# Two 16-head attentions: scores from float32r halves on alternating array halves, maxima over 1024 columns, heads unrolled with three operand slots

## The chip, the cores and the metric

One core of one Trainium2 chip runs the whole program. The metric is the device time of one execution in microseconds; lower is better. Of the kernel before, three executions were timed: 2091.22, 2088.09 and 2091.04 us, median 2091.04.

## The reference, cut to what matters

A two-layer model over x of 2048 tokens by 128. Each layer normalises x, computes an attention branch s and a feed-forward branch g, and adds s * g to x. Float32 throughout. The change touches the two 16-head attentions, each with heads of 8 columns over all 2048 tokens:

```python
# layer 0: every key seen by every query
qkv = zn @ w_qkv
scores = jnp.einsum('bhqd,bhkd->bhqk', q, k) / SCALING      # H = 16, HD = 8, SCALING = sqrt(8)
att = jax.nn.softmax(scores, axis=-1)
out = jnp.einsum('bhal,bhlv->bhav', att, v)
...
# layer 1: causal
scores = jnp.einsum('bqhd,bkhd->bhqk', q, k) * SCALE
causal_bias = (1.0 - jnp.tril(jnp.ones((t, t)))) * -10000.0
attn = jax.nn.softmax(scores + causal_bias, axis=-1)
out = jnp.einsum('bhqk,bkhd->bqhd', attn, v)
```

The rest (a two-layer local attention with its feed-forward as layer 0's other branch, a mixture of experts as layer 1's) stays as it is.

## The kernel before, in words

The program is a row of stages, each a block with an instruction stream per engine and a barrier of all engines at its end: load and normalise, `project` (proj0), `attention` (mix0, all keys), gathering of the heads, local attention and feed-forward, gating, `project` (proj1), `attention` (mix1, causal), gathering, experts.

`project` (line 499) makes q and k with their columns on the partitions and splits each value into three bf16 parts that add up to it: ACT rounds the product, DVE subtracts, ACT rounds the rest, DVE subtracts again. SP stores the parts in DRAM (lines 527 to 529), six DMAs of 512 KB.

`attention` (line 150) puts, for every head, all 3x3 combinations of a query part and a key part one below the other: 72 rows of `QS` and `KS`, then zero rows to row 96, then three rows for the negated maximum of each query, also in three bf16 parts, against rows of ones in `KS`. So one bf16 matmul with 96 rows gives the exact scores, and one with 99 rows gives scores less the maximum. All heads have their own columns of `QS` and `KS`; SP loads a head by six DMAs (lines 224, 226), two heads ahead; ACT fills the constant rows by DMA from an input array (line 361).

For each head the work goes through PE in this order, written out by `max_schedule` and `pv_plan`:

- **Maxima.** `max_tile` (line 269): 128 queries stationary, up to 512 keys moving, into one of three slots `ps_max` of a PSUM bank each (matmul at line 284; in mix1 the tile on the diagonal gets a 128x128 bf16 mask matmul, line 289). DVE reduces each tile to one column (line 389). mix0 has 64 tiles a head, mix1 40, of which 16 masked. When a head's tiles are through, DVE folds the parts (line 395), PE transposes the 128x16 result (line 295), DVE splits it in three bf16 parts (lines 401 to 407), and POOL issues three DMAs that lay them into the rows of `QS` (line 258).
- **Exponentials.** `exp_unit` (line 297): 128 keys stationary, up to 512 queries moving, into one of four slots `ps_exp` (line 304; masks in line 308). ACT takes the exponential into `probs` (line 376). mix0 has 64 units a head (16 key blocks of four), mix1 58, of which 16 masked.
- **Values.** `pv` (line 312): for each key block, the value head (32 columns, one of them ones, for the sum) stationary against `probs`, in float32, four chunks of queries in four column groups of the array (line 322), one PSUM bank `ps_out` for the head. At the head's end DVE copies it out (line 412) and POOL copies the next value head (line 250).

While head h goes through exponentials and values, the maxima of head h+1 are interleaved, one tile after most units, a quarter of a head ahead. Before the first head all its maxima run alone, and in the last head there are none. PE waits for a slot by semaphore inside `max_tile` (line 278) and `exp_unit` (line 300), in program order, so what stands behind waits too. Heads 1 to H-3 run in a hardware loop on PE (line 349), with similar loops on the other engines; the slots of a head repeat in a fixed pattern (`turns`, `had_before`):

```python
def head(h, heads_after):
    pe.wait_ge(m_loaded, h * (16 * PARTS) + 16 * PARTS)
    for u in range(NU):
        exp_unit(h, u)
        for heads, k in plan[u]:
            ...max_tile(h + heads, k) or transpose_max(h + 1)
        for b in pv_plan[u]:
            ...pv(h, b) or pv(h - 1, NT + b)
```

Of the kernel before, what the change touches and what calls it, by code (L numbers as in the profile page):

```python
# [9 lines left out]
BF16 = mybir.dt.bfloat16  # L10
ALU = mybir.AluOpType
# [17 lines left out]
ROWS = PARTS * PARTS * HD  # L29
MROW = 96  # L30
KROWS = MROW + PARTS
# [61 lines left out]
def turns(n, slots):  # L93


    order = [i % slots for i in range(n)]
    if n % slots == 1:
        order[-1] = 1
    return order


def had_before(order):

    n = len(order)
    return [max(v for v in range(i - n, i) if order[v % n] == slot) for i, slot in enumerate(order)]


def max_schedule(causal):

    units, mtiles = attention_units(causal), max_tiles(causal)
    ends = lambda w: np.cumsum(w) / np.sum(w)
    unit_end = ends([(TPC - first) * P + 32 for _, _, first in units])
    tile_end = ends([n + 64 for _, _, _, n in mtiles])
    share, turn_lag, _ = PACE[causal]
    ahead = int(np.sum(tile_end <= share))
    stream = [(1, k) for k in range(ahead, len(mtiles))] + [(2, k) for k in range(ahead)]
    plan, last = [], None
    for u, at in enumerate(unit_end):  # L120
        now = []
        while stream:
            heads, k = stream[0]
            if heads - 1 + tile_end[k] > at + share:
                break
            if heads == 2 and (last is None or u < last + 2 * turn_lag):
                break
            now.append(stream.pop(0))
            if now[-1] == (1, len(mtiles) - 1):
                last = u  # L130

        if last is not None and u == last + turn_lag:
            now.append((1, TURN))
        plan.append(now)
    plan[-1] += stream
    return plan, ahead


TURN = -1
MAX_KEYS = 512  # L140
MAX_SLOTS = 3
EXP_SLOTS = 4
PROB_SLOTS = 3

PACE = [(0.25, 3, 4), (0.25, 3, 4)]


def attention(nc, mem, name, causal):  # L150


# [4 lines left out]
    first_head = lambda h: isinstance(h, int) and h == 0  # L157
    blocks = list(dict.fromkeys(kb for kb, _, _ in units))
    group_of = [[u for u, x in enumerate(units) if x[0] == kb] for kb in blocks]
    plan, ahead = max_schedule(causal)  # L160
    slot_of = turns(NU, EXP_SLOTS)
    before = had_before(slot_of)
    mslot_of = turns(NM, MAX_SLOTS)
    mbefore = had_before(mslot_of)
    pslot_of = turns(NT, PROB_SLOTS)
    pbefore = had_before(pslot_of)


    pv_plan, latest = [[] for _ in range(NU)], 2 * NU
    for b in reversed(range(NT)):  # L170
        after = min(c for c in range(b + 1, b + 1 + NT) if pslot_of[c % NT] == pslot_of[b])
        limit = group_of[after % NT][0] + (NU if after >= NT else 0)
        latest = min(group_of[b][-1] + PACE[causal][2], limit, latest)
        pv_plan[latest % NU].insert(0, b - NT if latest >= NU else b)

    last_pv = max(u for u, now in enumerate(pv_plan) if -1 in now)
    early = ahead + sum(heads == 1 for now in plan[:last_pv + 1] for heads, _ in now)

    with stage(nc, name) as (ctx, sem):
# [3 lines left out]

        QS, KS = mem.QS, mem.KS
# [4 lines left out]
        m_rest = sb("m_rest", [NT, P], F32)  # L189
        m_parts = sb("m_parts", [NT, PARTS, P], BF16)  # L190

# [5 lines left out]
        filled_first = sem("filled_first")  # L197
        filled_rest = sem("filled_rest")
        loads = [sem(f"loads{s}") for s in range(2)]
        heads_loaded = sem("heads_loaded")  # L200
# [7 lines left out]
        m_ready = sem("m_ready")  # L208
# [8 lines left out]
        @block.sync  # L217
        def _(sp):
            def load_rows(h, s):

                rows = bass.ds(h * HD, HD)
                for g in range(PARTS):
                    r = slice(g * PARTS * HD, (g + 1) * PARTS * HD)
                    sp.dma_start(QS[r, bass.ds(h * T, T)], mem.q_parts_dram[g:g + 1, rows, :].broadcast_to(
                        [PARTS, HD, T])).then_inc(loads[s], 16)
                    sp.dma_start(KS[r, bass.ds(h * T, T)], mem.k_parts_dram[:, rows, :]).then_inc(loads[s], 16)

            n_dma = 2 * PARTS * 16

            load_rows(0, 0)  # L230
            load_rows(1, 1)
            with sp.Fori(0, H // 2 - 1) as i:
                for s in range(2):

                    sp.wait_ge(loads[s], i * n_dma + n_dma)
                    sp.sem_inc(heads_loaded, 1)  # L236
                    load_rows(i * 2 + (s + 2), s)
            for s in range(2):
                sp.wait_ge(loads[s], n_dma * (H // 2))
                sp.sem_inc(heads_loaded, 1)  # L240

        @block.gpsimd
        def _(pool):
            nc.gpsimd.memset(v_head[:], 0.0).then_inc(v_cleared, 1)
# [3 lines left out]

            def stage(h):
                nc.gpsimd.tensor_copy(v_head[:, :, 0:HD],  # L250
                                      mem.v_tok[:, :, bass.ds(h * HD, HD)]).then_inc(v_staged, 1)
            stage(0)


            def load_max(h):
                pool.wait_ge(m_ready, h + 1)
                for g in range(PARTS):
                    pool.dma_start(  # L258
                        QS[MROW + g:MROW + g + 1, bass.ds(h * T, T)].rearrange("o (i p) -> o i p", p=P),
                        m_parts[:, g, :]).then_inc(m_loaded, 16)  # L260
            load_max(0)
            with pool.Fori(1, H) as h:
                load_max(h)
                pool.wait_ge(pv_done, h * NT)
                stage(h)

        @block.tensor
        def _(pe):
            def max_tile(h, k):
                i, half, key0, n = mtiles[k]  # L270
                if k == 0:
                    if not first_head(h):
                        pe.wait_ge(m_ready, h)
                    pe.wait_ge(heads_loaded, h + 1)
                    if isinstance(h, int) and h < 2:
                        pe.wait_ge(filled_rest if h else filled_first, 48)
                elif mbefore[k] >= 0:
                    pe.wait_ge(max_taken, h * NM + (mbefore[k] + 1))
                out = ps_max[mslot_of[k]]
                last = causal and key0 + n == (i + 1) * P  # L280
                for a in range(0, n, CH):
                    m = min(CH, n - a)
                    masked = last and a + m == n
                    mm = nc.tensor.matmul(out[:, a:a + m],  # L284
                                          QS[0:MROW, bass.ds(h * T + i * P, P)],
                                          KS[0:MROW, bass.ds(h * T + (key0 + a), m)],
                                          start=True, stop=not masked)
                    if masked:
                        mm = nc.tensor.matmul(out[:, n - P:n], mem.ident_bf[:, :], mem.hide_later_keys[:, :],  # L289
                                              start=False, stop=True)  # L290
                mm.then_inc(max_scores, 1)

            def transpose_max(h):
                pe.wait_ge(max_folded, h + 1)
                nc.tensor.transpose(ps_max[0][0:NT, 0:P], neg_max[:, :], mem.ident[:, :]).then_inc(max_scores, 1)

            def exp_unit(h, u):
                kb, c, first = units[u]
                if not first_head(h) or before[u] >= 0:
                    pe.wait_ge(probs_ready, h * NU + (before[u] + 1))  # L300
                out, n = ps_exp[slot_of[u]], (TPC - first) * P
                masked = causal and c == kb % NC
                queries = QS[0:KROWS, bass.ds(h * T, T)].rearrange("r (j c p) -> r c j p", c=NC, p=P)
                mm = nc.tensor.matmul(out[:, 0:n].rearrange("k (j p) -> k j p", p=P),  # L304
                                      KS[0:KROWS, bass.ds(h * T + kb * P, P)],
                                      queries[:, c, first:TPC, :], start=True, stop=not masked)
                if masked:
                    mm = nc.tensor.matmul(out[:, 0:P], mem.ident_bf[:, :], mem.hide_earlier_queries[:, :],  # L308
                                          start=False, stop=True)
                mm.then_inc(exp_scores, 1)  # L310

            def pv(h, b):

                pe.wait_ge(probs_ready, h * NU + (group_of[b][-1] + 1))
                if b == 0:
                    pe.wait_ge(v_staged, h + 1)
                    if not first_head(h):
                        pe.wait_ge(out_taken, h)
                for u in group_of[b]:
                    kb, c, first = units[u]  # L320
                    last = u == max(v for v in range(NU) if units[v][1] == c)
# [1534 lines left out]
```

## Time and profile before

| | us |
|---|---|
| median of three executions | 2091.04 |
| lowest and highest | 2088.09, 2091.22 |
| the profiled execution, span from first to last instruction | 2088.9 |
| PE busy in it (matmuls) | 1853.9 |
| DVE, ACT, POOL busy | 1468.4, 1224.6, 316.6 |
| mix0, from its first instruction to its first matmul | 49.0 to 60.1 |
| mix1, the same | 1424.5 to 1435.1 |

The profile follows one execution on the chip. Times are microseconds from the start of the span, unless marked ns. PE is the matmul engine, PEld its weight loads (they overlap), DVE the vector engine, ACT the scalar engine, POOL the general engine, SP the queue that issues DMAs. In a row of the timeline stand start, duration, engine, line, operation, output<-inputs, shape and how many are merged, and in brackets how long the engine was idle before and what released it. A matmul's duration runs from its start to the modelled end of its results; the next may start before, so the distance of starts tells what a matmul costs in a stream. A float32 matmul leaves two records.

### The profile page before, as it was taken

The page shows a single profiled execution, that of the slowest core. Times are in us where ns is not written, and L with a number is a line of the kernel's source. Part 1 is how long each engine was busy: PE and PEld are TensorE (multiplying, and loading weights), DVE is VectorE, ACT ScalarE, POOL GpSimd, SP SyncE. Part 2 cuts the span into 40 slices and gives each one's busy share as a digit, 9 for nine tenths or more (in the row PEclk, how much of TensorE's full clock was granted, in tenths as well). Part 3 has the DMA queues.
Part 4 walks back from the last instruction along what each step waited for, and adds up shares of the span by engine and source line. Part 5 has one row for each costly group of instructions (what it writes and reads, how often), then busy time and mean ns, then how long its engine had stood idle before and what let it go on. Part 6 is the DMA issues. An engine that isn't in the chain of part 4 may idle for free. (4 is left out here: it accounts for less than half of the span.)

```text
span 2088.9 us, 42262 instructions
## 1 busy us (share of the span) xinstructions
PE 1853.9 (89%) x12264; PEld 807.0 (39%) x12264; DVE 1468.4 (70%) x2946; ACT 1224.6 (59%) x2949; POOL 316.6 (15%) x366
## 2 busy tenths in 40 slices
PE   3799999999999999689977899665799999999888
PEld 1122222222222222346654566442234444344446
DVE  5888888888888885267755677646677877777232
ACT  2067676676766768457752777422466666666440
POOL 2000000000000000155532555400000000000010
PEclk9599999999999999879998999886899999999965
DMA  3311000000000000301100001005110000000100
GB/s 112 103 79 61 0 0 0 0 0 0 0 0 0 0 0 1 135 19 24 28 20 3 22 23 28 14 13 153 76 79 8 0 0 0 0 0 1 35 0 21
DMA packets 31605, 55.56 MB, mean 27 GB/s; under 512 B 13286, under 2 KB 16856, under 8 KB 31032
## 3 DMA queue, kind: packets, MB, share of 16 engines
q1 hardware_dynamic: 26732, 47.69, 6.9%
q10 hardware_dynamic: 1740, 6.69, 1.4%
q0 software_dynamic: 3072, 0.40, 0.1%
q8 instruction: 35, 0.57, 0.1%
q14 instruction: 26, 0.21, 0.0%
HBM read 35.75 MB, written 9.44 MB: 22 GB/s over the span
## 5 line engine op out<-in xcount | busy, mean ns | idle before, releaser
L376 ACT ACTIVATE mix_probs<-mix_ps_exp 128x512 f32<-128x512 f32 (+3 forms) x1952 | 859.5, 516 | 471.1 <-PE mix_ps_exp L304 368.0
L389 DVE TENSOR_REDUCE mix_part_max<-mix_ps_max 128x1 f32<-128x512 f32 (+3 forms) x1664 | 989.2, 652 | 203.1 <-PE mix_ps_max L284 116.2
L284 PE MATMUL mix_ps_max<-mix_KS,mix_QS 96*128 (+2 forms) x1664 | 628.6, 386 | 74.8 <-SPq L236 31.9
L304 PE MATMUL mix_ps_exp<-mix_QS,mix_KS 99*128 (+4 forms) x1952 | 603.4, 341 | 1.2 <-ACT mix_probs L376 0.8
L322 PE MATMUL mix_ps_out<-mix_probs,mix_v_head 128*32 128x512 f32 (+3 forms) x3904 | 463.0, 521 | 0.6 <-ACT mix_probs L376 0.5
L304 PEld LDWEIGHTS mix_ps_exp<-mix_QS,mix_KS 99*128 (+1 forms) x1952 | 178.1, 98 | 458.1 <-issue 255.4
L284 PEld LDWEIGHTS mix_ps_max<-mix_KS,mix_QS 96*128 (+1 forms) x1664 | 163.2, 98 | 296.8 <-DVE mix_part_max L389 126.6
L258 POOL DMA_DIRECT2D mix_QS<-mix_m_parts x96 | 47.0, 490 | 962.8 <-DVE mix_m_parts L407 959.6
L1059 ACT ACTIVATE local_probs<-local_ps_s,local_neg_max,local_inv_norm_q 128x128 f32<-128x128 f32 x256 | 113.3, 462 | 71.3 <-DVE local_neg_max L1126 71.3
L322 PEld LDWEIGHTS mix_ps_out<-mix_probs,mix_v_head 128*32 128x32 f32 x3904 | 79.9, 108 | 157.7 <-ACT mix_probs L376 123.8
L1093 DVE TENSOR_TENSOR local_straight_k<-local_ps_k,local_cos 128x512 f32<-128x512 f32 x32 | 22.1, 691 | 94.3 <-ACT local_squares_k L1019 94.3
L924 PE MATMUL local_ps_s<-local_kT,local_qT 64*64 64x128 f32 x1024 | 71.9, 281 | 0.0
L412 DVE COPY heads_out<-mix_ps_out 128x512 f32 (+1 forms) x32 | 21.9, 686 | 65.5 <-PE mix_ps_out L322 65.5
L924 PEld LDWEIGHTS local_ps_s<-local_kT,local_qT 64*64 64x64 f32 x1024 | 56.1, 136 | 28.3 <-issue 28.3
L289 PE MATMUL mix_ps_max<-hide_later_keys,identity_bf 128*128 128x128 bf16 x256 | 58.1, 227 | 0.0
L859 POOL TENSOR_TENSOR local_inv_norm_k<-local_norms_k,local_minus_half 128x8 f32<-128x8 f32 x32 | 52.8, 1651 | 30.2 <-DVE local_norms_k L1106 30.0
L864 POOL TENSOR_TENSOR local_straight_q<-local_straight_q,local_turned_q 128x512 f32<-128x512 f32 x32 | 53.1, 1658 | 24.9 <-DVE local_turned_q L1099 24.9
L308 PE MATMUL mix_ps_exp<-hide_earlier_queries,identity_bf 128*128 128x128 bf16 x256 | 56.5, 221 | 0.0
L869 POOL TENSOR_TENSOR local_inv_norm_q<-local_norms_q,local_minus_half 128x8 f32<-128x8 f32 x32 | 54.4, 1700 | 11.9 <-DVE local_norms_q L1106 11.7
L854 POOL TENSOR_TENSOR local_straight_k<-local_straight_k,local_turned_k 128x512 f32<-128x512 f32 x32 | 40.6, 1268 | 93.6 <-DVE local_turned_k L1099 93.6
L1059 ACT ACTIVATION_READ_ACCUMULATOR local_probs<-local_ps_s,local_neg_max,local_inv_norm_q 128x1 f32 x256 | 53.4, 208 | 0.0
L1122 DVE TENSOR_REDUCE local_neg_top<-local_ps_s 128x4 f32<-128x512 f32 x64 | 43.9, 686 | 10.2 <-PE local_ps_s L924 10.0
(189 smaller groups left out, 1793.5 us busy)
## 6 DMA issues: line engine op xcount, KB each, us to landing
mix_QS<-q_parts SPq DMA_DIRECT2D x96, 96.0 KB
mix_KS<-k_parts SPq DMA_DIRECT2D x96, 96.0 KB
local_v_shift<-local_v SPq DMA_DIRECT2D x62, 128.0 KB, 2.2
q_parts<-proj_parts SPq DMA_DIRECT2D x6, 512.0 KB, 2.6
k_parts<-proj_parts SPq DMA_DIRECT2D x6, 512.0 KB, 2.6
mix_QS<-in_fill ACTq DMA_DIRECT2D x2, 1440.0 KB
mix_KS<-in_fill ACTq DMA_DIRECT2D x2, 1440.0 KB
mix_QS<-mix_m_parts POOLq DMA_DIRECT2D x96, 4.0 KB, 1.6
```

Of the source, the lines that this page charges most:

```text
L284: mm = nc.tensor.matmul(out[:, a:a + m], QS[0:MROW, bass.ds(h * T + i * P, P)], KS[0:MROW, bass.ds(h * T + (key0 + a), m)], start=True, st ...
L289: mm = nc.tensor.matmul(out[:, n - P:n], mem.ident_bf[:, :], mem.hide_later_keys[:, :], start=False, stop=True)
L304: mm = nc.tensor.matmul(out[:, 0:n].rearrange("k (j p) -> k j p", p=P), KS[0:KROWS, bass.ds(h * T + kb * P, P)], queries[:, c, first:TPC, ...
L308: mm = nc.tensor.matmul(out[:, 0:P], mem.ident_bf[:, :], mem.hide_earlier_queries[:, :], start=False, stop=True)
L322: mm = nc.tensor.matmul(ps_out[32 * c:32 * c + VW, first * P:CH], v_head[:, kb, :], probs[:, pslot_of[b], c, first * P:CH], start=(b == 0) ...
L376: nc.scalar.activation(probs[:, pslot_of[b], c, first * P:CH], ps_exp[slot_of[u]][:, 0:(TPC - first) * P], ACT.Exp, scale=SCALE).then_inc( ...
L389: nc.vector.tensor_reduce(part_max[:, i, half:half + 1], ps_max[mslot_of[k]][:, 0:n], AX.X, ALU.max).then_inc(max_taken, 1)
L859: nc.gpsimd.tensor_tensor(inv_norm["k"][:, :], norms["k"][:, :], minus_half[:, :], ALU.pow).then_inc(inverted["k"], 1)
L864: nc.gpsimd.tensor_tensor(straight["q"][:, :, :], straight["q"][:, :, :], turned["q"][:, :, :], ALU.add).then_inc(added["q"], 1)
L869: nc.gpsimd.tensor_tensor(inv_norm["q"][:, :], norms["q"][:, :], minus_half[:, :], ALU.pow).then_inc(inverted["q"], 1)
L924: mm = nc.tensor.matmul(ps_s[q, half, j, :], qT[r, j, q], kT[r, j, w * WIN:w * WIN + SLOTS], start=False, stop=(j == 3), skip_group_check= ...
L1059: nc.scalar.activation(probs[:, n, :], ps_s[:, half, j, :], ACT.Exp, bias=neg_max[:, n:n + 1], scale=inv_norm["q"][:, hd:hd + 1], accum_ou ...
```

## The change: what it does

`project` splits q and k into two float32r halves instead of three bf16 parts: ACT rounds the product to float32r, DVE subtracts; four DMAs of 1 MB store them. In `attention` a head has 2x2 combinations, 32 rows, then a row of zeros (`QS`) or ones, and the maximum in two halves: 33 rows for the maxima, 35 for the exponentials. This stack lies twice in the array's rows, from row 0 and from row 64, and the matmuls alternate between the two. There are three slots of operands for heads, loaded by eight DMAs of 128 KB, waiting for the scores of the head three before. The constant rows are set by POOL with memsets, each waiting for the one before. `MAX_KEYS` is 1024 (two PSUM banks, two matmuls on the two halves of the array), with two `ps_max` slots and three `ps_exp` slots; mix0 then has 32 maximum tiles a head, mix1 24. Masks stay bf16 with 128 rows and go before their score matmul. Maximum tiles are placed after every second unit; the transposed maximum takes a slot in turn; its split has two steps less. All heads are unrolled, and the hardware loops go.

```diff
-PARTS = 3
-ROWS = PARTS * PARTS * HD
-MROW = 96
-KROWS = MROW + PARTS
+HALVES = 2
+ROWS = HALVES * HALVES * HD
+GROUP = 64
+MROW = ROWS + 1
+KROWS = MROW + HALVES
+HEAD_SLOTS = 3
...
-MAX_KEYS = 512
-MAX_SLOTS = 3
-EXP_SLOTS = 4
-PROB_SLOTS = 3
-PACE = [(0.25, 3, 4), (0.25, 3, 4)]
+MAX_KEYS = 1024
+MAX_SLOTS = 2
+EXP_SLOTS = 3
+PROB_SLOTS = 3
+SHARE, TURN_LAG, PV_LAG = 0.25, 2, 4
...
+        now = [(1, TURN)] if u == turn_at else []
+        while u % 2 and stream:
...
+            for h in range(H):
+                s, rows = h % HEAD_SLOTS, slice(h * HD, (h + 1) * HD)
+                if h >= HEAD_SLOTS:
+                    sp.wait_ge(exp_scores, (h - HEAD_SLOTS + 1) * NU)
+                for r in range(0, P, GROUP):
+                    for n in range(HALVES):
+                        half = slice(r + n * HALVES * HD, r + (n + 1) * HALVES * HD)
+                        sp.dma_start(QS[s][half, :].bitcast(F32), mem.q_parts_dram[n:n + 1, rows, :].broadcast_to(
...
+                        sp.dma_start(KS[s][half, :].bitcast(F32), mem.k_parts_dram[:, rows, :]
...
+            for n, (s, r) in enumerate((s, r) for s in range(HEAD_SLOTS) for r in range(ROWS, P, GROUP)):
+                if n:
+                    pool.wait_ge(filled, 2 * n)
+                nc.gpsimd.memset(QS[s][r:r + 1, :].bitcast(F32), 0.0).then_inc(filled, 1)
+                pool.wait_ge(filled, 2 * n + 1)
+                nc.gpsimd.memset(KS[s][r:r + KROWS - ROWS, :].bitcast(F32), 1.0).then_inc(filled, 1)
+            pool.wait_ge(filled, 2 * HEAD_SLOTS * (P // GROUP))
...
+            for h in range(H):
+                pool.wait_ge(max_taken, (h + 1) * (NM + 1))
+                for g in range(P // GROUP):
+                    for n in range(HALVES):
+                        r = g * GROUP + MROW + n
+                        pool.dma_start(QS[h % HEAD_SLOTS][r:r + 1, :].bitcast(F32).rearrange("o (i p) -> o i p", p=P),
+                                       m_parts[:, n, :].bitcast(F32)).then_inc(m_loaded, 16)
+                if h:
+                    pool.wait_ge(pv_done, h * NT)
...
+                if M >= MAX_SLOTS:
+                    pe.wait_ge(max_taken, M - MAX_SLOTS + 1)
...
+                if masked:
+                    nc.tensor.matmul(out[:, n - P:n], mem.ident_bf[:, :], mem.hide_later_keys[:, :],
+                                     start=True, stop=False, skip_group_check=True)
                 for a in range(0, n, CH):
...
+                    m, r = min(CH, n - a), (M + a // CH) % 2 * GROUP
                     mm = nc.tensor.matmul(out[:, a:a + m],
...
+                                          QS[s][r:r + MROW, i * P:(i + 1) * P],
+                                          KS[s][r:r + MROW, key0 + a:key0 + a + m],
+                                          start=not (masked and a + m == n), stop=True, skip_group_check=True)
...
+                s, U, r = h % HEAD_SLOTS, h * NU + u, u % 2 * GROUP
+                if U >= EXP_SLOTS:
+                    pe.wait_ge(probs_ready, U - EXP_SLOTS + 1)
...
-            head(0, 2)
-            with pe.Fori(1, H - 2) as h:
-                head(h, 2)
-            head(H - 2, 1)
-            head(H - 1, 0)
...
+            for h in range(H):
+                pe.wait_ge(m_loaded, (h + 1) * (P // GROUP) * HALVES * 16)
+                for u in range(NU):
+                    exp_unit(h, u)
...
-                for c in range(NC):
-                    act.wait_ge(rest_ready, n * NC + c + 1)
-                    nc.scalar.activation(parts[n][:, 1, c * CH:(c + 1) * CH], rest[:, c * CH:(c + 1) * CH],
-                                         ACT.Copy).then_inc(second_part, 1)
...
+                    nc.vector.tensor_tensor(parts[n][:, 1, col], ps[4 * (1 - n) + c][:, :],
+                                            parts[n][:, 0, col].bitcast(F32), ALU.subtract).then_inc(second_part, 1)
```

## Rows read from the trace of the kernel before

**Rows 1.** The page, first part: busy us (share of the span) and instructions.

```profile
PE 1853.9 (89%) x12264; PEld 807.0 (39%) x12264; DVE 1468.4 (70%) x2946; ACT 1224.6 (59%) x2949; POOL 316.6 (15%) x366
```

**Rows 2.** Windows, core 0: first maxima, a mix0 head, a mix1 head.

```profile
core 0: us, PE busy (x) PEld busy (x) DVE busy (x) ACT busy (x) POOL busy (x), PEclk, DMA share, GB/s
60.00:100.00 40.00, 38.23 (x65) 6.72 (x65) 38.67 (x65) 0.00 (x0) 0.00 (x0) 0.50 0.46 111
400.00:447.78 47.78, 46.72 (x261) 13.74 (x257) 41.48 (x72) 33.26 (x64) 1.75 (x4) 1.00 0.00 0
1700.00:1730.56 30.56, 29.87 (x249) 12.36 (x247) 24.15 (x47) 20.70 (x59) 1.76 (x4) 1.00 0.00 0
```

**Rows 3.** Timeline of POOL (start us, us, what), heads of mix0, then mix1.

```profile
387.25 1.56 POOL L258 DMA_DIRECT2D mix_QS<-mix_m_parts  x3 [34.12 <-DVE mix_m_parts L407]
400.61 0.30 POOL L250 COPY mix_v_head<-s 128x128 f32 x1 [11.80 <-PE mix_ps_out L322]
...
448.39 0.30 POOL L250 COPY mix_v_head<-s 128x128 f32 x1 [11.80 <-PE mix_ps_out L322]
...
1696.93 0.30 POOL L250 COPY mix_v_head<-s 128x128 f32 x1 [6.72 <-PE mix_ps_out L322]
...
1727.49 0.30 POOL L250 COPY mix_v_head<-s 128x128 f32 x1 [6.72 <-PE mix_ps_out L322]
```

**Rows 4.** Timeline of one key block of mix0, all engines.

```profile
403.27 0.39 PE L304 MATMUL mix_ps_exp<-mix_QS,mix_KS 99*128 x1
...
403.49 0.38 PE L284 MATMUL mix_ps_max<-mix_KS,mix_QS 96*128 x1
...
403.69 2.06 ACT L376 ACTIVATE mix_probs<-mix_ps_exp 128x512 f32<-128x512 f32 x4 [0.86 <-PE mix_ps_exp L304]
...
403.91 2.48 DVE L389 TENSOR_REDUCE mix_part_max<-mix_ps_max 128x1 f32<-128x512 f32 x4 [0.23 <-PE mix_ps_max L284]
...
405.11 1.07 PE L322 MATMUL mix_ps_out<-mix_probs,mix_v_head 128*32 128x512 f32 x8
...
406.11 0.39 PE L304 MATMUL mix_ps_exp<-mix_QS,mix_KS 99*128 x1
```

**Rows 5.** DVE: lines L389, L412 (ns min/median/max); timeline of one fold.

```profile
L389 DVE TENSOR_REDUCE mix_part_max<-mix_ps_max x1664: 277/680/693, 60.9 to 1930.3; 128x1 f32<-128x512 f32 x163, 128x1 f32<-128x256 f32 x8, 128x1 f32<-128x384 f32 x7, 128x1 f32<-128x128 f32 x7
...
L412 DVE COPY heads_out<-mix_ps_out x32: 677/690/692, 161.7 to 1960.3; 128x512 f32 x26, 128x512 f32<-128x512 f32 x6
...
1716.75 0.22 DVE L395 TENSOR_REDUCE mix_neg_max<-mix_part_max 128x16 f32<-128x64 f32 x1
1717.43 0.28 DVE L401 CAST mix_m_parts<-mix_ps_max 16x128 bf16<-16x128 f32 x1 [0.46 <-PE mix_ps_max L295]
```

**Rows 6.** Timeline: f32 matmuls and weight loads of 128 columns, projection.

```profile
40.19 3.73 PE L556 MATMUL proj_ps<-w,zn_wide 128*128 128x128 f32 x32
40.19 3.54 PEld L556 LDWEIGHTS proj_ps<-w,zn_wide 128*128 128x128 f32 x31 [0.24 <-issue]
```

**Rows 7.** Timeline of ACT in the last head of mix0.

```profile
825.70 8.47 ACT L376 ACTIVATE mix_probs<-mix_ps_exp 128x512 f32<-128x512 f32 x17
```

**Rows 8.** Groups of instructions, mix1, 1500 to 1900 us: the masks of exponentials.

```profile
L308 PE MATMUL mix_ps_exp<-hide_earlier_queries,identity_bf 128*128 128x128 bf16 x210 | 46.3, 220 | 0.0
```

**Rows 9.** Timeline of PE, local attention: 128-row and 64-row matmuls.

```profile
963.26 0.38 PE L919 MATMUL local_ps_s<-window_masks_sb,identity_bf 128*128 128x512 bf16 x1
963.57 1.09 PE L924 MATMUL local_ps_s<-local_kT,local_qT 64*64 64x128 f32 x16
964.59 0.39 PE L919 MATMUL local_ps_s<-window_masks_sb,identity_bf 128*128 128x512 bf16 x1
```

**Rows 10.** Timeline at the start of mix0: POOL's memsets, PE's first matmul.

```profile
49.03 0.53 POOL L244 MEMSET mix_v_head<- 128x512 f32 x1 [19.69 <-POOLq L57]
49.62 0.13 POOL L246 MEMSET mix_v_head<- 128x16 f32 x1
...
60.13 6.26 PE L284 MATMUL mix_ps_max<-mix_KS,mix_QS 96*128 96x512 bf16 x11 [16.21 <-SPq L236]
```

More of the change, by code:

```diff
@@ L10 @@
 BF16 = mybir.dt.bfloat16
+F32R = mybir.dt.float32r
 ALU = mybir.AluOpType
@@ L90, in max_tiles, with max_schedule @@
     return tiles
[L93 to L112, printed above, removed]
-    ends = lambda w: np.cumsum(w) / np.sum(w)
[L114 to L119, printed above, removed]
+TURN = -1
+MAX_KEYS = 1024
[3 more added lines that the diff above has]
+SHARE, TURN_LAG, PV_LAG = 0.25, 2, 4
+def max_schedule(units, mtiles):
+    NU, NM = len(units), len(mtiles)
+    ends = lambda w: np.cumsum(w) / np.sum(w)
+    unit_end = ends([(TPC - first) * P + 100 for _, _, first in units])
+    tile_end = ends([n + 80 for _, _, _, n in mtiles])
+    ahead = int(np.sum(tile_end <= SHARE))
+    stream = [(1, k) for k in range(ahead, NM)] + [(2, k) for k in range(ahead)]
+    plan, turn_at = [], None
     for u, at in enumerate(unit_end):
-        now = []
-        while stream:
+        now = [(1, TURN)] if u == turn_at else []
+        while u % 2 and stream:
             heads, k = stream[0]
-            if heads - 1 + tile_end[k] > at + share:
+            if heads - 1 + tile_end[k] > at + SHARE:
                 break
-            if heads == 2 and (last is None or u < last + 2 * turn_lag):
+            if heads == 2 and (turn_at is None or u < turn_at):
                 break
             now.append(stream.pop(0))
[L129 to L133, printed above, removed]
+            if now[-1] == (1, NM - 1):
+                turn_at = u + TURN_LAG
         plan.append(now)
@@ L156, in attention @@
     NU, NM = len(units), len(mtiles)
-    first_head = lambda h: isinstance(h, int) and h == 0
     blocks = list(dict.fromkeys(kb for kb, _, _ in units))
     group_of = [[u for u, x in enumerate(units) if x[0] == kb] for kb in blocks]
[L160 to L177, printed above, removed]
+    last_of = [max(u for u in range(NU) if units[u][1] == c) for c in range(NC)]
+    plan, ahead = max_schedule(units, mtiles)
+    pv_after = [[] for _ in range(NU)]
+    for b in range(NT):
+        pv_after[(group_of[b][-1] + PV_LAG) % NU].append(b if group_of[b][-1] + PV_LAG < NU else b - NT)
+    last_pv = max(u for u, after in enumerate(pv_after) if min(after, default=0) < 0)
+    early = ahead + sum(heads == 1 and k != TURN for now in plan[:last_pv + 1] for heads, k in now)
     with stage(nc, name) as (ctx, sem):
@@ L269, in max_tile @@
             def max_tile(h, k):
-                i, half, key0, n = mtiles[k]
+                i, _, key0, n = mtiles[k]
+                s, M = h % HEAD_SLOTS, h * (NM + 1) + k
                 if k == 0:
[L272 to L278, printed above, removed]
@@ L1684, in constants @@
         "spread": spread.reshape(1 + PARTS * E, PAIRS, P),
-        "fill": np.stack([np.full((MROW - ROWS, T), bits, np.uint16) for bits in (0, 0x3F80)]),
     }
```

232 lines of the change are left out of this document (79 added, 153 removed).

## The prediction

> **What bounds the kernel now.** I read the page first: of 2088.9 us PE is busy 89%, DVE 70%, ACT 59% [rows 1]. An average over unlike stages decides nothing, so I took the windows next. The change touches two stages, the full attention (mix0) and the causal one (mix1). In one head of mix0 PE is busy 46.72 of 47.78 us, DVE 41.48, ACT 33.26; in one head of mix1 PE 29.87 of 30.56, DVE 24.15, ACT 20.70; both at granted clock 1.00, the 2.4 GHz level [rows 2]. POOL's copies of the value head give these periods [rows 3].
>
> The timeline of one key block of mix0 shows what PE does [rows 4]: from 403.27 to 406.11 us, 2.84 us, it starts eight bf16 score matmuls 0.22 us apart (four for the exponentials, four for the maxima), then one group of value products. In the same block DVE works 2.48 us on four maxima and ACT 2.06 us on four exponentials. Eight starts of 0.219 are 1.75; the other 1.09 are the value products with the hand-overs on either side. PE is the bound, DVE a close second. 16 blocks make 45.4 us; the other 2.3 of the head lie around the fold of the maxima. So a cheaper score matmul pays only until DVE's maxima bound the head; the two edits must be priced together.
>
> **The change part by part.** *Maxima over 1024 columns.* A reduce costs 277 ns at the shortest (128 columns) and 680 ns at 512 in the median [rows 5]: (680-277)/384 = 1.05 ns a column. In a run the 512-column one takes 2.48/4 = 0.62 us [rows 4], so 1024 take 0.62+512x1.05 = 1.157 us (at most 1.24, two of the old). A mix0 head then has 32x1.157 = 37.0 us where it had 64x0.62 = 39.7.
>
> *Float32r scores in halves of the array.* No row shows float32r, nor two row halves at once. From below: bf16's 0.219 us for 512 columns [rows 4], halved by pairing, 0.11. From above: f32 passes, 32 records for 16 matmuls in 3.73 us, 0.117 us for each 128 columns [rows 6], so 0.47 us for one pass of 512 and 0.93 for the two that f32 makes. I take one pass at bf16's rate: f32 leaves two records a matmul, and a half that is stored rounded is the shorter number, nearer in kind to bf16's one pass, though as many bytes as f32. And I take pairing, because the four column groups of a value product already share the array: eight 512-column f32 passes fit in the 1.00 us from 405.11 to 406.11 [rows 4], where they would need 3.7 in turn. Two loads per pair remain; a 128-column f32 load and pass together keep a beat of 0.117 us [rows 6], so s = 0.117 us per matmul. The ends, 0.11 and 0.93, stay for the range.
>
> The Trainium skill ("TensorE: Matmul & The Clock Gate", Measured speedup vs the span model) measures four row tiles at 3.07 times one, not 4. At that efficiency a pair would give s near 0.14, an estimate from that page; mix1 would take 26 us more and the sum below end near 2045. No row here bears it out or denies it.
>
> *A mix0 head after.* PE 8x0.117+1.09 = 2.03 us a block, ACT 2.06, DVE 2x1.157 = 2.31: DVE bounds. I add the 0.1 us a block that PE loses today to DVE and ACT (the eight starts take 1.84 from 403.27 to 405.11, not 1.75): 16x2.41 = 38.6. DVE then pays in full what PE hid: the fold, now 0.22 + 0.46 waiting for the transpose + 0.28 for the rounding + as much for one subtraction (two steps go, and the next head's first tile no longer waits for it) = 1.24 [rows 5], and the copy of the head's output, 0.69 [rows 5]. Together 40.5, so -7.3 for each of the 15 heads beside which the next head's maxima run: **-109 us**. The last head has no maxima; ACT sets it (17 exponentials in 8.47 us [rows 7]): nothing.
>
> *A mix1 head after.* It has 2x17,408 score columns, 68 matmuls of 512: 68x0.219 = 14.9 us now, 68x0.117 = 8.0 after, -6.9; masks part some pairs, so I count -5.8. Against it stand the 32 masks a head, which stay 128-row bf16 matmuls (0.22 us long, hidden in the stream today [rows 8]) among 64-row ones. The local attention shows such a change: 512 bf16 columns start at 963.26 and should be through at 963.48, the 64-row tiles begin at 963.57; their eight pairs of 0.117 end at 964.51, the next 128-row matmul begins at 964.59 [rows 9]. So 0.09 and 0.08 us, at most 0.26 with the mask's own 128 columns and a longer drain; I take 0.22 a mask, 7.0 a head. Net +1.2, times 15: **+18 us**. From below, changes hidden, the head falls to DVE's 24.15, -96 in all; from above, masks at 0.26 and half the pairs lost, +74.
>
> The skill ("TensorEngine Tiling (Array Packing)", Key Properties) says that changing the tiling mode drains the engine, which speaks against these masks. By that rule the gaps above come from the change itself and each mask pays both; were they only the wait of one bank for its mask, the sum would fall toward 1910.
>
> *Fill rows by memset.* Twelve memsets on POOL, each waiting for the one before, replace ACT's fill DMAs, and PE's first tile waits for all. 512 columns took 0.53 us, 16 took 0.13 [rows 10]: 0.81 ns a column, 1.77 us for 2048, 22 us with the hand-overs. PE starts at 49.0+22 = 71.0, not 60.13; the first head's loads, today in by 60.13 though of 0.6 MB and not 1 MB, should be in by then. Both stages: **+22 us** (0 if one-row memsets are fast, 44 at twice the price). POOL's value memsets and first copy queue behind, needed only some 40 us later. The first head's maxima, alone on DVE (64 in 38.67 us at half clock [rows 2]), become 32x1.157: **-3 us** over both stages.
>
> *At nothing:* the new loads (eight of 128 KB a head instead of six of 96) wait on SP for the scores three heads back; nothing else is queued on SP, and a slot is free for most of a head before its first tile. A fourth 0.5 us issue on POOL, now ahead of the wait for the value products: today the three go out at 387.25, and the next head begins over 10 us later, just before the copy at 400.61 [rows 3]. Three exponential slots instead of four: the fourth score waits for the first exponential, over 1 us after its own, and ACT has 2.06 of 2.41. One f32 rounding less in the projections: DMA stores end those stages (-2 to +3 each). Unrolling moves no engine work.
>
> Sum: 2091.0-109+18+22-3 = **2019 us** (the span 2088.9 to 2016.9, plus the 2.1 between it and the median of 2091.04).
>
> **The rivals.** *B: a score column is not halved* (chance 0.24). Either the halves do not run together, so that part of the change does not do what it says, or one float32r pass keeps f32's rate and pairing only makes it 0.23. With s = 0.219 mix0 stays at 2.84 a block, mix1 pays its masks: 2091+0+15x7.0+22-3 = 2215; with 0.23, 8x0.011x16x15 = 21 and 68x0.011x15 = 11 more, 2247. With everything else as above, -34.8+196s a head pair times 15, plus 19, crosses zero at s = 0.171: from there the change is slower. For it: f32's two passes of 0.47. Against it: the value products' shared array.
>
> *C: two wide slots turn into the wait* (0.08). A 1024 slot is free later than a 512 one and there are two, not three, while PE is in order: behind a waiting max tile stand exponentials and the value products. If PE returns only when DVE has emptied both, a block costs 2x(1.157+0.38), the 0.38 a matmul's length [rows 4], 3.07 us: +3.7 a head instead of -7.3, 2184. Against it: PE's value products take 1.0 us, less than one reduce.
>
> *D: float32r at f32's pass rate and no pairing, or the clock falling* (0.12). s = 0.47: a block of 4.85, +32 a mix0 head, +24 a mix1 head, near 2954. The first head's maxima show a granted clock of 0.50 while PE starts a matmul only every 0.6 us [rows 2]; a PE kept waiting by DVE might fall there and double 2.03.
>
> **How the numbers follow.** My forecast has 0.56, its own range 1930 to 2090 (mask and memset bounds). The measurement tells about 0.2%, 4 us, from no change. Faster: 0.55, nearly all of the forecast; same: 0.03, the forecast's upper edge; slower: B, C, D, 0.42 with rounding. 1935 to 2250 takes in the forecast but its tails, B and C, and leaves out D.
>
> **What would show it.** Right: mix0 head periods of about 40.5 us in POOL's copies with DVE busy over 95%; float32r starts in twos, 0.23 us a pair; reduces of about 1.16 us in runs; first score matmul near 71 us; mix1 heads at 31 to 32, with gaps around each mask; clock 1.00. Wrong: float32r starts 0.22 or 0.47 us apart, a mix0 head still PE-bound, or DVE idle before each wide reduce.

## The result, and the profile after

The changed kernel takes 2967.36 us (median of four executions, 2963.15 to 2969.38) against 2091.13 us before (2088.09 to 2092.23): a ratio of 1.419 [1.417, 1.421]. Forecast were 2019 us, and 1935 to 2250 as the range. The profiled execution has a span of 2967.6 us.

The page, parts 1 and 2: the busy times, answering to [rows 1], and the granted clock in 40 slices of 74 us.

```profile
PE 2721.5 (92%) x12264; PEld 1165.0 (39%) x12264; DVE 1424.5 (48%) x2098; ACT 1244.2 (42%) x2933; POOL 373.9 (13%) x422
...
PEclk8555555555555555569998997555555555555575
```

PE is busy 868 us longer than in [rows 1], and DVE, which was to become the bound, fell to 48%. The clock row says where: 5 in every slice of both attentions, mostly 9 between them. The windows view gives one stretch of each attention (busy us and counts of PE, PEld, DVE, ACT, POOL, then granted clock, DMA share, GB/s), for [rows 2]:

```profile
400.00:460.00 60.00, 60.00 (x213) 20.15 (x211) 33.09 (x28) 27.81 (x54) 0.29 (x1) 0.50 0.04 18
2150.00:2250.00 100.00, 99.14 (x418) 39.79 (x418) 38.28 (x47) 36.95 (x99) 4.11 (x9) 0.50 0.04 16
```

The granted clock is 0.50, the 1.2 GHz level, while the records of PE leave no gap in mix0 and 0.86 of 100 us in mix1. The heads' periods follow from POOL's copies in its timeline (start, us, operation, count, idle before and its releaser), for [rows 3]:

```profile
412.80 0.29 POOL L214 COPY mix_v_head<-s 128x128 f32<-128x128 f32 x1 [19.00 <-PE mix_ps_out L272]
...
485.66 0.29 POOL L214 COPY mix_v_head<-s 128x128 f32<-128x128 f32 x1 [19.00 <-PE mix_ps_out L272]
...
2202.53 0.29 POOL L214 COPY mix_v_head<-s 128x128 f32<-128x128 f32 x1 [14.17 <-PE mix_ps_out L272]
...
2262.69 0.29 POOL L214 COPY mix_v_head<-s 128x128 f32<-128x128 f32 x1 [14.38 <-PE mix_ps_out L272]
```

A mix0 head takes 72.86 us, not 47.78; two mix1 heads take 60.16 and 59.62 (the next copy is at 2322.31), not 30.56. Fifteen heads of each make 376 and 441 us of the 876. One key block of mix0 in the timeline, for [rows 4]:

```profile
430.85 0.79 PE L259 MATMUL mix_ps_exp<-mix_QS,mix_KS 35*128 35x512 f32 x2
...
431.44 0.63 PE L235 MATMUL mix_ps_max<-mix_KS,mix_QS 33*128 33x512 f32 x2
...
431.87 1.31 PE L259 MATMUL mix_ps_exp<-mix_QS,mix_KS 35*128 35x512 f32 x2
432.12 1.22 DVE L320 TENSOR_REDUCE mix_part_max<-mix_ps_max 128x1 f32<-128x1024 f32 x1 [1.80 <-PE mix_ps_max L235]
432.39 0.28 PEld L259 LDWEIGHTS mix_ps_exp<-mix_QS,mix_KS 35*128 35x128 f32 x1 [0.61 <-ACT mix_probs L309]
...
432.39 1.22 PE L235 MATMUL mix_ps_max<-mix_KS,mix_QS 33*128 33x512 f32 x2
433.54 0.20 PEld L272 LDWEIGHTS mix_ps_out<-mix_probs,mix_v_head 128*32 128x32 f32 x8 [0.65 <-ACT mix_probs L309]
433.54 1.94 PE L272 MATMUL mix_ps_out<-mix_probs,mix_v_head 128*32 128x512 f32 x8
...
435.40 0.79 PE L259 MATMUL mix_ps_exp<-mix_QS,mix_KS 35*128 35x512 f32 x2
```

The block lasts 4.55 us where it had 2.84. The value products, which the change leaves alone, take 1.86 us, not 1.00, from their start to the next score: the clock, and no new work. The scores take the other 2.69. A pair costs 0.43 us (431.44 to 431.87), and DVE waits 1.80 us for PE before a maximum. Not all of the 2.69 is the clock: the fourth score's weights wait 0.61 us for ACT to leave a slot (432.39), so the third score runs without its partner.

The start of mix0, against [rows 10], from the timeline:

```profile
50.06 1.80 POOL L197 MEMSET mix_QS<- 1x2048 f32 x1 [20.58 <-POOLq L61]
...
70.47 1.80 POOL L199 MEMSET mix_KS<- 3x2048 f32 x1
...
72.82 0.79 PE L235 MATMUL mix_ps_max<-mix_KS,mix_QS 33*128 33x512 f32 x2 [28.65 <-DMA mix_KS<-k_parts]
```

From the stage's first instruction to its first matmul lie 22.8 us where there were 11.1. The last memset ends at 72.27, and the profile puts PE's wait down to a load that lands a little later. With the same 11.7 in mix1, 840 of the 876 us are placed; the rest lies in the first and last heads.

### The profile page after: what moved, and what is told of

It reads as the page before. It is cut to its first block and busy times, and to the rows that moved or that the text cites. A ratio compares the mean times of both kernels' runs of the same rounds, so it can differ in the third digit from the quotient of the medians.

```text
span 2967.6 us, 33310 instructions
## 1 busy us (share of the span) xinstructions
PE 2721.5 (92%) x12264; PEld 1165.0 (39%) x12264; DVE 1424.5 (48%) x2098; ACT 1244.2 (42%) x2933; POOL 373.9 (13%) x422
## 5 line engine op out<-in xcount | busy, mean ns | idle before, releaser
L320 DVE TENSOR_REDUCE mix_part_max<-mix_ps_max 128x1 f32<-128x1024 f32 x896 | 969.6, 1090 | 1029.5 <-PE mix_ps_max L235 1026.7
L309 ACT ACTIVATE mix_probs<-mix_ps_exp 128x512 f32<-128x512 f32 (+3 forms) x1952 | 886.6, 513 | 1335.3 <-PE mix_ps_exp L259 1330.3
L259 PE MATMUL mix_ps_exp<-mix_QS,mix_KS 35*128 35x512 f32 (+3 forms) x1952 | 919.0, 671 | 11.1 <-ACT mix_probs L309 11.1
L272 PE MATMUL mix_ps_out<-mix_probs,mix_v_head 128*32 128x512 f32 (+3 forms) x3904 | 825.2, 893 | 0.0
L235 PE MATMUL mix_ps_max<-mix_KS,mix_QS 33*128 33x512 f32 (+3 forms) x1664 | 760.0, 684 | 42.6 <-DMA mix_KS<-k_parts 28.7
L259 PEld LDWEIGHTS mix_ps_exp<-mix_QS,mix_KS 35*128 35x128 f32 x1952 | 430.8, 295 | 798.6 <-issue 529.8
L235 PEld LDWEIGHTS mix_ps_max<-mix_KS,mix_QS 33*128 33x128 f32 x1664 | 335.7, 308 | 100.1 <-DVE mix_part_max L320 34.6
L272 PEld LDWEIGHTS mix_ps_out<-mix_probs,mix_v_head 128*32 128x32 f32 x3904 | 102.4, 139 | 268.8 <-ACT mix_probs L309 242.0
L256 PEld LDWEIGHTS mix_ps_exp<-hide_earlier_queries,identity_bf 128*128 128x128 bf16 x256 | 26.6, 104 | 153.3 <-issue 101.6
L231 PEld LDWEIGHTS mix_ps_max<-hide_later_keys,identity_bf 128*128 128x128 bf16 x256 | 27.1, 106 | 123.5 <-issue 73.8
L778 POOL TENSOR_TENSOR local_inv_norm_q<-local_norms_q,local_minus_half 128x8 f32<-128x8 f32 x32 | 54.4, 1699 | 11.9 <-DVE local_norms_q L1015 11.7
```

The lines of the kernel that those rows point to most:

```text
L235: mm = nc.tensor.matmul(out[:, a:a + m], QS[s][r:r + MROW, i * P:(i + 1) * P], KS[s][r:r + MROW, key0 + a:key0 + a + m], start=not (masked ...
L272: mm = nc.tensor.matmul(ps_out[32 * c:32 * c + VW, first * P:CH], v_head[:, kb, :], probs[:, B % PROB_SLOTS, c, first * P:CH], start=(b == 0),
L309: nc.scalar.activation(probs[:, B % PROB_SLOTS, c, first * P:CH], ps_exp[U % EXP_SLOTS][:, 0:(TPC - first) * P], ACT.Exp, scale=SCALE).the ...
L320: nc.vector.tensor_reduce(part_max[:, i, half:half + 1], ps_max[M % MAX_SLOTS][:, 0:n], AX.X, ALU.max).then_inc(max_taken, 1)
L778: nc.gpsimd.tensor_tensor(inv_norm["q"][:, :], norms["q"][:, :], minus_half[:, :], ALU.pow).then_inc(inverted["q"], 1)
```

## The experiments

All but e10 and e11 are single executions beside one of the kernel before on the same chip (2091.15 us for e1 to e4, 2086.87 for e5 to e8; for e9 to e11 a median of 2089.72). Edits are against the changed kernel unless said otherwise. The first question was what holds the clock down: the float32r type, the few rows, the alternating halves, or waits.

**e1: rows filled to a whole half.** Each half's stack is filled up to 62 rows (maxima) and 64 (exponentials) with rows that add nothing, zeros in `QS` against ones in `KS`.

```diff
-MROW = ROWS + 1
-KROWS = MROW + HALVES
+KROWS = GROUP
+MROW = KROWS - HALVES
...
-                nc.gpsimd.memset(QS[s][r:r + 1, :].bitcast(F32), 0.0).then_inc(filled, 1)
+                nc.gpsimd.memset(QS[s][r:r + KROWS - ROWS, :].bitcast(F32), 0.0).then_inc(filled, 1)
```

> The change with each half of the array filled up to 62 and 64 rows (30 rows of zeros; the row of maxima moved to the end of the half), nothing else. Theory R (the granted clock stays at 0.50 because 33 to 35 rows keep too little of the array at work): clock 1.00 in both attentions, a mix0 block near 2.3 to 2.5 us where the change has 4.55, 1980 to 2080 us in all. Theory T (float32r matmuls hold the clock down whatever their rows): clock 0.50, within 1% of 2967. Theory S (the hand-overs between 64-row, 128-row and 32-column matmuls, or PE's waits, hold it down): clock 0.50, within 1% of 2967.

2551.64 us, 416 less than the changed kernel, but far above the 1980 to 2080 of theory R. The clock row of its page, then two windows:

```profile
PEclk8599999999999889989998655555555555555575
```

```profile
400.00:500.00 100.00, 90.73 (x557) 32.40 (x555) 86.76 (x79) 71.29 (x139) 4.70 (x11) 1.00 0.07 26
...
1800.00:1900.00 100.00, 99.14 (x421) 40.07 (x422) 37.78 (x47) 36.85 (x99) 4.11 (x9) 0.50 0.04 14
```

Rows of zeros bring mix0 to 1.00, with PE *less* busy than before they were there; mix1 stays at 0.50. A mix0 head takes 46.6 us, 6 more than the prediction's 40.5, though the clock is right now. A block of it in the timeline:

```profile
421.69 0.50 PE L259 MATMUL mix_ps_exp<-mix_QS,mix_KS 64*128 64x512 f32 x2
...
422.03 0.40 PE L235 MATMUL mix_ps_max<-mix_KS,mix_QS 62*128 62x512 f32 x2
...
422.26 0.39 PE L259 MATMUL mix_ps_exp<-mix_QS,mix_KS 64*128 64x512 f32 x1
422.28 2.06 ACT L309 ACTIVATE mix_probs<-mix_ps_exp 128x512 f32<-128x512 f32 x4 [0.84 <-PE mix_ps_exp L259]
422.48 2.44 DVE L320 TENSOR_REDUCE mix_part_max<-mix_ps_max 128x1 f32<-128x1024 f32 x2 [0.45 <-PE mix_ps_max L235]
422.93 0.18 PEld L259 LDWEIGHTS mix_ps_exp<-mix_QS,mix_KS 64*128 64x128 f32 x1 [0.71 <-ACT mix_probs L309]
...
422.94 0.72 PE L235 MATMUL mix_ps_max<-mix_KS,mix_QS 62*128 62x512 f32 x2
...
423.59 1.06 PE L272 MATMUL mix_ps_out<-mix_probs,mix_v_head 128*32 128x512 f32 x8
424.58 0.50 PE L259 MATMUL mix_ps_exp<-mix_QS,mix_KS 64*128 64x512 f32 x2
```

A pair costs 0.23 us (422.03 to 422.26). The fourth score, which would run beside the third at 422.26, is loaded at 422.93, when the first exponential (from 422.28) has left its slot. The block lasts 2.89 us.

**e2: one half only.** The same 33 and 35 rows, never alternating.

```diff
-                    m, r = min(CH, n - a), (M + a // CH) % 2 * GROUP
+                    m, r = min(CH, n - a), 0
...
-                s, U, r = h % HEAD_SLOTS, h * NU + u, u % 2 * GROUP
+                s, U, r = h % HEAD_SLOTS, h * NU + u, 0
```

> The change with every score matmul in the first half of the array, 33 and 35 rows, no alternation. All theories of the clock: 0.50 again. It tells what pairing is worth: if two halves really run together, eight scores that take 2.69 us now take 8 x 0.43 = 3.4 us or more, a block of about 5.3, 3200 to 3400 us; if pairing does nothing, 2967.

3371.26 us. A window of mix0, and the first matmuls of two blocks in the timeline:

```profile
400.00:500.00 100.00, 100.00 (x288) 47.23 (x287) 44.93 (x40) 38.70 (x72) 2.22 (x5) 0.50 0.04 17
```

```profile
430.73 1.22 PE L259 MATMUL mix_ps_exp<-mix_QS,mix_KS 35*128 35x512 f32 x2
...
436.30 1.22 PE L259 MATMUL mix_ps_exp<-mix_QS,mix_KS 35*128 35x512 f32 x2
```

A block of 5.57 us and a head of 89.78 instead of 4.55 and 72.86: the halves do run together, at the lower level too.

**e3: bf16 halves.** The same rows and alternation, with bf16 tiles for the two halves (the scores are less exact then).

```diff
-F32R = mybir.dt.float32r
+F32R = BF16
```

> The change with bf16 in place of float32r for the halves of q, k and the maximum (two bf16 parts, so the scores are less exact), same 33 and 35 rows, same alternation. Theory R: clock 0.50, 2850 to 2970. Theory T: clock 1.00, 1980 to 2100. Theory S: 0.50, 2850 to 2970.

2719.39 us; a window of mix0:

```profile
400.00:500.00 100.00, 100.00 (x390) 14.83 (x386) 60.23 (x55) 49.77 (x96) 3.77 (x9) 0.50 0.02 6
```

Still 0.50, a head of 66.9 us: the type isn't what holds the clock. The head is 6 us shorter than the changed kernel's, and the total below the range expected; the weight loads are busy 14.83 of 100 us here, against 20.15 of 60 there, but no run shows that this is the reason.

**e4: one stack over all rows.** 126 and 128 rows, zeros in most of them, float32r, no alternation.

```diff
-GROUP = 64
-MROW = ROWS + 1
-KROWS = MROW + HALVES
+GROUP = 128
+KROWS = GROUP
+MROW = KROWS - HALVES
```

> The change with one stack of 126 and 128 rows (zeros between), no alternation, float32r. Theory R: clock 1.00; a mix0 block of 8 x 0.22 + 1.1 = 2.85 us, 2080 to 2200 in all. Theory T: clock 0.50, as the run with one half, 3200 to 3400. Theory S: clock 1.00 in mix0 (no 64-row mode), 2080 to 2200.

2245.99 us; windows of mix0 and mix1:

```profile
400.00:500.00 100.00, 99.98 (x512) 47.74 (x511) 77.83 (x72) 65.76 (x128) 2.51 (x6) 1.00 0.03 12
1600.00:1700.00 100.00, 98.56 (x690) 50.88 (x689) 63.43 (x79) 58.45 (x162) 3.76 (x9) 1.00 0.04 15
```

1.00 in both attentions, masks included, but without pairs a mix0 head takes 50.4 and a mix1 head 36.2 us, and the total lies above the range expected.

**e9: the rows of e1 in one half only** (both edits, e1's and e2's).

> The 64-row version with every score matmul in the first half, no alternation. Theory W (what matters is how much of the array works at once: 64 rows alone are as little as 33 beside 35): clock 0.50 in both attentions, 3300 to 3400 us as with 33 rows in one half. Rival (a matmul of 64 rows suffices by itself): clock 1.00 in mix0, a block of 2.85 to 3.1, 2150 to 2600 in all.

3367.91 us, with a window of mix0 like e2's:

```profile
400.00:500.00 100.00, 100.00 (x288) 47.34 (x288) 44.63 (x40) 38.24 (x71) 2.21 (x5) 0.50 0.04 17
```

So mix0 stands like this (rows of a maximum and an exponential matmul; head periods from POOL's copies):

| kernel | rows | halves in use | type | granted clock | head, us |
|---|---|---|---|---|---|
| before | 96, 99 | one stack | bf16 | 1.00 | 47.8 |
| after | 33, 35 | two | float32r | 0.50 | 72.9 |
| e1 | 62, 64 | two | float32r | 1.00 | 46.6 |
| e2 | 33, 35 | one | float32r | 0.50 | 89.8 |
| e9 | 62, 64 | one | float32r | 0.50 | 89.8 |
| e3 | 33, 35 | two | bf16 | 0.50 | 66.9 |
| e4 | 126, 128 | one stack | float32r | 1.00 | 50.4 |

PE is busy 100% in every row at 0.50. Two halves are found at both levels, and so are 62 and 64 rows; only filled rows *and* both halves, or one tall stack, stand at 1.00.

**e6: e1 without the masks of mix1.** This leaves out the causal mask inside the tiles on the diagonal. It asks whether the masks, which go between the two matmuls of a pair, hold mix1 at 0.50.

```diff
-                masked = causal and key0 + n == (i + 1) * P
+                masked = False
...
-                masked = causal and c == kb % NC
+                masked = False
```

> The 64-row version without the 32 mask matmuls of a head in mix1 (so mix1 leaves out the causal mask inside the diagonal tiles). Theory P (masks part the pairs in mix1, so that half of the array works alone much of the time, and this holds the clock at 0.50): clock 1.00 in mix1, head 25 to 29 us, 2000 to 2080 in all. Rival (mix1's short products, waits or hand-overs hold the clock): clock 0.50 in mix1, head 52 to 58, 2440 to 2540.

2135.29 us, 55 above the range of theory P; a window of mix1, then a piece of mix1 with masks, from the timeline of the changed kernel:

```profile
1600.00:1700.00 100.00, 91.14 (x689) 40.34 (x681) 72.09 (x91) 65.47 (x187) 6.65 (x15) 1.00 0.09 35
```

```profile
2503.88 0.29 PE L256 MATMUL mix_ps_exp<-hide_earlier_queries,identity_bf 128*128 128x128 bf16 x1
2504.09 0.79 PE L259 MATMUL mix_ps_exp<-mix_QS,mix_KS 35*128 35x512 f32 x2
2504.82 0.29 PE L231 MATMUL mix_ps_max<-hide_later_keys,identity_bf 128*128 128x128 bf16 x1
2505.04 0.79 PE L235 MATMUL mix_ps_max<-mix_KS,mix_QS 33*128 33x512 f32 x1
2505.76 1.08 PE L272 MATMUL mix_ps_out<-mix_probs,mix_v_head 128*32 128x512 f32 x4
```

Without masks the heads run mostly at 1.00 (the windows from 1700 to 1800 and 1800 to 1900 us are at 0.93) and take 31.2 us instead of about 60 in e1. With them the pair at 2504.09 and the lone matmul at 2505.04 both last over 0.7 us until the next form starts, where a pair in mix0 costs 0.43. Even so, this kernel is 48 us behind the one before: the clock (with the masks' own work) is most of the loss, not all that separates the change from a gain.

**e7: wide maxima alone**, in the kernel before.

```diff
-MAX_KEYS = 512
-MAX_SLOTS = 3
-EXP_SLOTS = 4
+MAX_KEYS = 1024
+MAX_SLOTS = 2
+EXP_SLOTS = 3
```

> The kernel before with maxima over 1024 columns alone (two wide slots and three exponential slots as in the change, bf16 scores with 96 and 99 rows). Theory: PE still bounds mix0 at 2.85 us a block, so nothing is gained, and the fourth score now waits for the first exponential: block 2.85 to 3.1, clock 1.00, 2090 to 2180. Rival (the wide maxima pay by themselves): below 2085.

2127.88 us, clock 0.93 over the span as before. A mix0 head takes 47.66 us (47.78 before), a mix1 head 32.50 (30.56): while the scores are bf16 the wide maxima neither help nor wait in mix0, and cost 2 us a head in mix1.

**e5: e1 with the value products one unit earlier**, so that they lie where PE waits for an exponential slot.

```diff
-SHARE, TURN_LAG, PV_LAG = 0.25, 2, 4
+SHARE, TURN_LAG, PV_LAG = 0.25, 2, 3
```

> The 64-row version with the value products of a block placed one unit earlier (after the third exponential score of the next block instead of the fourth), nothing else. Theory X (in mix0 the fourth score waits 0.7 us for the first of three exponential slots, and the value products could run in that time): block 2.4 to 2.5 us instead of 2.90, mix0 head 40 to 42, 2450 to 2480 in all. Rival (the two slots of the maxima set the block): 2.9 as before, 2540 to 2560.

2423.42 us. A block of mix0 in the timeline, a window of mix0, then two of mix1, the first of them one whole head:

```profile
413.21 0.50 PE L259 MATMUL mix_ps_exp<-mix_QS,mix_KS 64*128 64x512 f32 x1
...
414.40 0.18 PEld L259 LDWEIGHTS mix_ps_exp<-mix_QS,mix_KS 64*128 64x128 f32 x1 [0.42 <-ACT mix_probs L309]
...
414.83 1.06 PE L272 MATMUL mix_ps_out<-mix_probs,mix_v_head 128*32 128x512 f32 x8
...
415.83 0.50 PE L259 MATMUL mix_ps_exp<-mix_QS,mix_KS 64*128 64x512 f32 x1
```

```profile
400.00:500.00 100.00, 96.07 (x590) 37.05 (x592) 89.84 (x85) 75.91 (x147) 5.34 (x12) 1.00 0.06 23
...
1548.81:1586.07 37.26, 36.99 (x249) 16.53 (x250) 22.63 (x29) 22.20 (x59) 2.20 (x5) 1.00 0.08 30
...
1600.00:1700.00 100.00, 99.93 (x469) 40.48 (x467) 43.38 (x54) 42.30 (x110) 4.41 (x10) 0.61 0.05 18
```

The block is 2.62 us and the head 43.27: the wait for the slot, 0.71 us before, is 0.42. In mix1 the granted clock goes up and down within the stage: by POOL's copies heads of 45.5 and 37.3 us come first, then three of 51 to 57, six of 61, and near the end again 45.5 and 37.4. The head of 37.26 us ran at 1.00 with all its masks. So the masks alone don't hold the clock at 0.50: taking them away mostly freed it in e6, but it can also rise with them in place.

**e8, e10, e11: a mixture.** mix0 and its `project` as in e5, mix1 and its `project` as in the kernel before; e10 also lets PE's first tile wait only for the memsets of its own operand slot; e11 is e10 with the value products one unit earlier still.

```diff
-    attention(nc, mem, name, causal)
+    if not causal:
+        attention(nc, mem, name, causal)
+        return
...
+        attention3(nc, mem, name, causal)
...
-                    if h == 0:
-                        pe.wait_ge(filled, 2 * HEAD_SLOTS * (P // GROUP))
+                    if h < HEAD_SLOTS:
+                        pe.wait_ge(filled, 2 * (h + 1) * (P // GROUP))
```

> mix0 (and the projection before it) as in the 64-row version with early value products, mix1 (and its projection) as in the kernel before. If the mix0 block is 2.4 to 2.5 us: 2091 - 15 x 6.5 + 11 = 2005, between 1985 and 2030. If it stays at 2.9: 2080 to 2110.

> The mixed version, and PE waits before head 0 only for the constant rows of its own slot (four memsets instead of twelve). mix0's first matmul starts 12 to 15 us earlier than at 71: 2040 - 13 = 2027, between 2020 and 2040. If the loads of head 0 come last, 2035 to 2040.

> As the run before, with the value products of a block two units earlier than in the change (after the second exponential score of the next block). If ACT's slots still delay PE's block of 2.62: 2.4 to 2.5, 15 x 16 x 0.15 = 36 less, 1990 to 2000. If PE now waits for the last exponential of the block before: block 2.62 or more, 2027 or slower.

e8: 2040.14 us, between the two ranges expected, with heads of 43.25 and 30.56. e10: 2044.52 us (median of four, 2041.48 to 2050.97), ratio 0.978 [0.976, 0.980]: it beats both kernels. e11: 2092.75 us, ratio 1.0016 [1.0007, 1.0026], with a mix0 head of 46.6 again: the slower of the two cases expected, and in its trace a score's weights wait 0.65 us for ACT's slot again (at 422.78). The shorter wait of e10 gave nothing (the total is 4 us above the 2035 to 2040 expected for that case), as its first matmul in the timeline shows, and in its profiled execution mix0 isn't wholly at full clock, by the window:

```profile
72.35 1.22 PE L235 MATMUL mix_ps_max<-mix_KS,mix_QS 62*128 62x512 f32 x4 [28.28 <-DMA mix_KS<-k_parts]
```

```profile
300.00:400.00 100.00, 97.38 (x585) 37.95 (x581) 88.10 (x82) 75.26 (x146) 4.41 (x10) 0.97 0.07 28
```

The first head's loads end as late as all twelve memsets did, so PE waits for them all the same.

## Why the prediction was wrong

**The step that failed** is the clock. Every duration of the sum was taken at the granted clock 1.00 of [rows 2], and "clock 1.00" was an outcome of the forecast rather than a step of it. The changed scores run at 0.50 throughout, with a busy PE. e1 gives back 416 us with zero rows alone, all of it in mix0; mix1 takes 31.2 us a head once its masks too are gone (e6), and 37.3 in the heads of e5 that ran at 1.00 with masks.

**Rival D** named "the clock falling" and a time near 2954, but its number is worked out from the other half of it, scores at f32's rate without pairing, and e1 and e2 show both of these wrong. That 2954 lies 13 us from the measured time is luck. Its reason for the clock was wrong too: it had PE kept waiting by DVE, while in the trace DVE waits for PE (1.80 us in the block above).

The other terms, by their steps:

- *Float32r scores in halves.* Right: one pass, paired, 0.23 us a pair in e1, so s = 0.115 where 0.117 was taken. Rival B falls. The Trainium skill ("TensorE: Matmul & The Clock Gate", Measured speedup vs the span model), whose factor for four tiles gave 0.14, is not borne out for these two.
- *Maxima over 1024 columns.* Right: two in 2.35 to 2.44 us, 1.18 to 1.22 each, where 1.157 was taken, below the bound of 1.24. At that price the 32 reduces of a head take 37.6 to 39.0 us against 39.7 before, so they save at most 2.1 of the 2.7 us counted on.
- *A mix0 head of 40.5 us, bound by DVE.* Wrong even at full clock: 46.6 in e1. "Three exponential slots at nothing" is the mistake. The forecast set the fourth score's wait against ACT's total of 2.06 us a block; but a slot comes free when its own exponential ends, whatever the total, and with PE at 0.23 us a pair the fourth score reaches it some 0.67 us early (422.26 against 422.93). What stands behind it in PE's order is the maxima and the value products, and ACT then idles 0.84 us for its next score. Moving the value products into that gap (e5) brings 43.27; DVE is busy 89.84 of 100 us there, short of the 95% that the forecast named, so DVE is still not what bounds the head.
- *Two wide slots as the wait (rival C).* Not seen: e1's block of 2.89 stays below C's 3.07 and its wait is for ACT, and e7's mix0 head is unchanged.
- *A mix1 head of 31.8 us with masks at 0.22.* Wrong at full clock too: 37.26 us in the head of e5 at 1.00. The masks' price was about right: e6's head without them takes 31.2 us, so 32 of them cost some 6.1, 0.19 each, an estimate since the two kernels also place the value products one unit apart. Too low was what the forecast left for the rest, 24.8 us (31.8 less 7.0) where e6 has 31.2. And the masks had an effect that was not foreseen: with them e1's mix1 stayed at 0.50. The Trainium skill ("TensorEngine Tiling (Array Packing)", Key Properties) has the array drain when the tiling mode changes. The rows agree: the lone matmul at 2505.04 holds the next form back for 0.72 us where a whole pair needs 0.43.
- *Fill rows by memset, +22.* Right in size: 1.80 us each where 1.77 was taken, and 11.7 us a stage. But the loads were not in before the memsets, and that this cost almost nothing is luck: PE starts 0.55 us after the last memset's end. e3, with loads of half the size, waits for POOL and starts 22.35 us into mix0; e10, with four memsets to wait for instead of twelve, waits for a load and starts 22.39 us in.
- *The chances.* The three rivals add up to 0.44, not to the 0.42 given to "slower".

By an estimate the change would have been slower at full clock too: e1's mix0 head (46.6), e5's mix1 head (37.3) and the forecast's own +22 and -3 give 2091 - 18 + 101 + 19, some 2190 us. Without masks (e6) it is still behind the kernel before; with mix1 left as it was and the value products moved (e10), it is 2.2% faster. So the arithmetic behind "faster" was half right for mix0 and wrong for mix1.

**Left open:** how much the clock asks for is not settled by these runs, nor why e5's mix1 goes up and down between the two levels where e1's, with the same masks, stays at 0.50. e10's 0.97 has a hint in its trace (a score that follows a wait of 1.31 us for the fold of the maxima lasts 0.79 us, as at half clock), but the wait alone can't be the reason: e5 has the same 1.31 us (at 411.35) in a window at 1.00, and e8, whose mix0 differs from e10's only in the wait before the first tile, is at 1.00 from 300 to 400 us.

## What to carry to other kernels

When a change makes a matmul smaller (fewer rows, half of the array), treat the granted clock of that stage as a term of the sum with two values, and price both: here it was worth 416 us in each attention (2967 to 2552 in e1, then to 2135 in e6, where the masks' own work is gone too), and filling with zero rows is a test of a few lines. After such a change read the granted clock by stage first, then the duration of instructions that the change didn't touch: the value products' 1.86 us instead of 1.00 said at once that the engine, not the work, had become slower. And when an engine in program order gets faster, check every slot that it will now reach earlier, not the sum of the work behind it.

## What the runs showed of the hardware that was not expected

- TensorE stayed at 0.50 (1.2 GHz) through two whole attentions while its records left no gap in mix0 (60.00 of 60.00 us) and little in mix1 (99.14 of 100). The Trainium skill ("TensorE: Matmul & The Clock Gate", What's actually happening) ties the clock to how busy PE has been; by that alone these stages would run at 1.00, and the runs decide: e1 is at 1.00 with PE busy 90.73 of 100 us.
- Rows of zeros changed the clock: e1 against the changed kernel, 0.50 to 1.00 in mix0 with nothing else altered but the place of the maxima's rows.
- Matmuls on the two halves run together at both levels: 0.43 us a pair of 512 columns at 0.50, 0.23 us at 1.00; in one half at 0.50 the block takes 1.02 us more (e2).
- With 128-row masks set between 64-row pairs mix1 stayed at 0.50 (e1), and without them it ran mostly at 1.00 (e6); yet in e5, masks in place, whole heads of 37.3 us ran at 1.00 between heads of 61.
